# A Mamba-2 layer and a mixture of experts on one core: u transposed kept in SBUF, dt computed token-major, the router product folded into out_proj

## The chip, the core and the metric

The kernel runs on one core of a Trainium2 chip, in fp32. The metric is the device time of one execution in microseconds (us), as the median of several; lower is better. Five engines work side by side and meet by semaphores: TensorE (PE in the profile, its weight loads PEld), VectorE (DVE), ScalarE (ACT), GpSimd (POOL) and SyncE (SP), the last of which only issues DMAs here. ACT and POOL have DMA queues too.

## The reference, cut to what matters

```python
# u: (2, 2048, 256). Layer 1, a Mamba-2 block
zxbcdt = u @ in_proj_w                      # z (512), xBC (768), dt (8)
dt = softplus(zxbcdt[..., -8:] + dt_bias)
xBC = silu(causal_conv4(xBC) + conv_bias)   # x (512), B (128), C (128)
A = -exp(A_log)
y = ssd(x * dt, A * dt, B, C) + D_param * x # state space scan, decay per head
y = y * silu(z)
y = y * rsqrt(mean(y**2) + eps) * norm_weight
x1 = layernorm(u + y @ out_proj_w)
# Layer 2, top-1 mixture of 8 experts
logits = x1 @ Wr                            # (4096, 8)
p, e = max and argmax of softmax(logits)
ffn = p * (gelu(x1 @ W1[e] + b1[e]) @ W2[e] + b2[e])
out = layernorm(x1 + ffn)
```

## The kernel before

The 4096 tokens are 32 chunks of 128, chunk c from batch c % 2. Each engine has a program of its own, written out by hand in the order in which it is to run, and waits on counters of the others. There are five stages.

**The dt stage** (`pre_steps`). The decays of all chunks are needed ahead of the loop. For 16 pairs of tiles SP loads u (L352, four buffers, so it waits for the transposes of four pairs before), PE transposes 128x128 blocks (L514), ACT copies the result to SBUF (L778), PE multiplies with the 8 dt columns of in_proj, giving 8 partitions x 256 tokens (L524), ACT copies that (L772), and PE transposes it back to token-major (L532). DVE computes softplus in two parts (L951 to L965), 20 and 12 chunks, each a series of dependent operations with one exponential of ACT's (L788) in between. Then come three products of PE's that make cumulative sums (L597 to L599), three exponentials of ACT's (L812 to L814) and a product of DVE's (L979). The large weights are loaded behind the last u.

**The step loop** (`step(t, par)`, t from 0 to 37). In step t each engine works on several chunks: chunk t gets its channel products (PE L583, 24 records) and conv taps (ACT L804 the last tap, DVE L992 the other three, 18 operations); chunk t-1 its decay matrix (POOL L429 builds the masked operand, PE L655, ACT exponentials L862, DVE L1008), the transposes of x (PE L664, ACT L868), z (PE L676, ACT L879) and x times dt (DVE L1016); chunk t-2 its y product (PE L637, L640, DVE L1025, L1037, L1046, L1054) and state (PE L699, POOL L435, DVE L1059); chunk t-3 its transposes of y (PE L690, ACT L895) and its mean square (ACT L886, POOL L441, L444); chunk t-4 out_proj (PE L614), residual (DVE L1033) and layernorm (DVE L1042, L1050, POOL L450 and L452 for the root, DVE L1068, which writes x1; SP L369 stores it). The next chunk of u is loaded again (SP L375), transposed (PE L565) and copied with its halo of three tokens (ACT L828, L830). x1 of chunk t-5 is transposed (PE L569), copied (ACT L824), multiplied with the router weights one step on (PE L624, 8 columns) and copied to `logits` (DVE L1063). ACT issues the loads of experts 0 to 4 in steps 0 to 4 and those of 5 to 7 in step 35.

**Routing** (DVE L1086 to L1169 with some help) makes softmax, argmax, the position of each token in blocks of 128 tokens of one expert, and per-block lists of row numbers. **The expert blocks** (39 of them) gather x1 rows from DRAM, transpose them (PE L734), multiply with W1 and W2 (PE L745, L757), and scatter the result rows.

## Time and profile before

| | us |
|---|---|
| median of 3 runs | 803.76 (800.38 to 803.97) |
| profiled execution, its own time | 801.41 |
| its span, first to last instruction | 799.6 |
| PE busy | 729.3 (91%) |
| DVE busy | 525.6 (66%) |
| ACT busy | 446.3 (56%) |
| POOL busy | 425.3 (53%) |
| dt stage, to the first conv tap | 0 to 53.25 |
| step loop with its tail, to the first operation of routing | 53.25 to 464.67 |
| routing, to the first product of the expert blocks | 464.67 to 501.6 |
| expert blocks and end | 501.6 to 799.6 |

Busy times are sums over instructions, and a busy PE is not PE at its peak, since its matmuls are pipelined and their ends modelled: the distance between starts says more. "Idle before" stands in square brackets behind a row, with the instruction that ended it. PEclk is the clock of TensorE that was granted, 1.00 being the higher of its two levels, 2.4 GHz, and 0.50 the lower, 1.2 GHz.

### The profile page before, as it was taken

How to read it: one execution, taken by the hardware profiler on the slowest of the kernel's cores; microseconds unless marked ns; L12 is line 12 of the kernel's file. 1: busy time of each engine (PE TensorE's matmuls, PEld its weight loads, DVE VectorE, ACT ScalarE, POOL GpSimd, SP SyncE). 2: the span in 40 equal slices, each digit the busy share in tenths (PEclk: the TensorE clock that was granted, in tenths of full speed). 3: DMA queues.
4: the chain of work that ended last, by engine and by line, in shares of the span. 5: the costliest groups of instructions: out<-in, count | busy, mean ns of one | idle time of the engine just before them, and what ended most of it. 6: DMA issues, size and time to landing. Idle time of an engine off the chain costs nothing. (4 is left out here: it accounts for less than half of the span.)

```text
span 799.6 us, 15705 instructions
## 1 busy us (share of the span) xinstructions
PE 729.3 (91%) x5224; PEld 605.1 (76%) x5224; DVE 525.6 (66%) x1418; ACT 446.3 (56%) x1065; POOL 425.3 (53%) x471
## 2 busy tenths in 40 slices
PE   6967999999999999999999624999999999999993
PEld 3545777887787787787786413899999999999992
DVE  0366999999999999999997568244444444444441
ACT  3447877887887888888886210333333333333330
POOL 0015677677677687686686307244444444444422
PEclk9989999999999999999999955899999999999997
DMA  5637601101101101101100470011101110111100
GB/s 140 196 104 245 224 21 41 36 25 41 35 28 41 35 27 41 34 28 41 34 22 21 145 271 9 31 41 40 37 27 38 41 40 28 39 41 36 27 8 0
DMA packets 35135, 47.20 MB, mean 59 GB/s; under 512 B 5133, under 2 KB 30225, under 8 KB 34930
## 3 DMA queue, kind: packets, MB, share of 16 engines
q1 hardware_dynamic: 20818, 20.12, 8.4%
q10 hardware_dynamic: 10496, 16.78, 6.0%
q0 software_dynamic: 3744, 9.31, 3.8%
q8 instruction: 44, 0.72, 0.4%
q14 instruction: 33, 0.27, 0.1%
HBM read 37.80 MB, written 9.31 MB: 59 GB/s over the span
## 5 line engine op out<-in xcount | busy, mean ns | idle before, releaser
L992 DVE SCALAR_TENSOR_TENSOR arena<-bank,arena 128x128 f32<-128x128 f32 x576 | 154.2, 343 | 6.7 <-ACT arena L804 6.6
L745 PE MATMUL bank<-arena 128*128 128x128 f32 x1248 | 148.1, 277 | 0.3 <-issue 0.3
L429 POOL TENSOR_TENSOR one_pass<-arena 128x1024 fp32r<-128x1024 f32 x64 | 120.0, 1896 | 51.2 <-DVE arena L979 51.2
L745 PEld LDWEIGHTS bank<-arena 128*128 128x128 f32 x1248 | 144.9, 194 | 0.7 <-issue 0.6
L757 PE MATMUL bank<-arena 128*128 x624 | 141.0, 379 | 0.0
L927 ACT ACTIVATE arena<-bank,arena 128x128 f32<-128x128 f32 x312 | 88.9, 368 | 85.2 <-PE bank L745 85.2
L757 PEld LDWEIGHTS bank<-arena 128*128 128x128 f32 x624 | 115.6, 190 | 14.1
L583 PEld LDWEIGHTS bank<-arena 128*128 128x128 f32 x768 | 93.5, 194 | 19.6 <-issue 13.9
L583 PE MATMUL bank<-arena 128*128 128x131 f32 x768 | 94.5, 280 | 4.7 <-DVE arena L992 2.6
L1195 DVE TENSOR_TENSOR arena<-bank,arena 128x256 f32<-128x256 f32 x39 | 16.6, 425 | 117.3 <-PE bank L757 117.3
L419 POOL TENSOR_TENSOR arena<-arena 128x512 f32<-128x512 f32 x32 | 33.5, 1046 | 96.8 <-ACT arena L868 96.8
L919 ACT COPY arena<-bank 128x256 f32<-128x256 f32 x39 | 14.5, 373 | 124.7 <-PE bank L734 124.7
L493 POOL TENSOR_SCALAR arena<-arena 128x1 f32<-128x1 f32 x39 | 8.9, 229 | 138.6 <-DVE arena L1204 138.6
L804 ACT ACTIVATE arena<-bank,arena 128x128 f32<-128x128 f32 x192 | 70.3, 458 | 3.1 <-PE bank L583 2.7
L614 PE MATMUL bank<-arena 128*128 128x256 f32 x256 | 61.0, 380 | 2.8 <-DVE arena L1063 2.8
L479 POOL DMA_INDIRECT arena<-x_rows,arena x39 | 57.3, 1470 | 10.9 <-issue 7.9
L676 PE MATMUL bank<-arena 128*128 128x512 f32 x128 | 60.3, 593 | 0.0
L1182 DVE COPY arena<-arena 128x2048 f32 x39 | 47.6, 1221 | 11.0 <-PE bank L745 10.0
L614 PEld LDWEIGHTS bank<-arena 128*128 128x128 f32 x256 | 46.1, 190 | 9.8 <-issue 3.5
L895 ACT COPY arena<-bank 128x512 f32<-128x512 f32 x32 | 18.8, 587 | 56.2 <-PE bank L690 56.2
L486 POOL DMA_INDIRECT out<-arena x39 | 40.7, 1043 | 17.7 <-issue 10.1
L1008 DVE TENSOR_TENSOR arena<-bank,arena 128x512 f32<-128x512 f32 x64 | 41.2, 686 | 4.4 <-ACT bank L862 1.7
(168 smaller groups left out, 1284.8 us busy)
## 6 DMA issues: line engine op xcount, KB each, us to landing
arena<-in_L_ffn_W ACTq DMA_DIRECT2D x16, 1024.0 KB, 7.8
arena<-in_L_attn_u SPq DMA_DIRECT2D x64, 128.0 KB, 2.2
arena<-in_L_attn_u SPq DMA_DIRECT2D x16, 256.0 KB, 2.8
x_rows<-arena SPq DMA_DIRECT2D x32, 128.0 KB, 1.7
arena<-in_L_attn_in_proj_w SPq DMA_DIRECT2D x1, 1280.0 KB, 5.8
arena<-in_L_ffn_b SPq DMA_DIRECT2D x1, 1024.0 KB, 10.4
arena<-x_rows,arena POOLq DMA_INDIRECT x39, 3.4
out<-arena POOLq DMA_INDIRECT x39, 2.5
```

The source lines that it names most:

```text
L429: pool.tensor_tensor(ub[part], heads(values, c, P), masks[:, M_LE, :].unsqueeze(1) .broadcast_to([P, NH, P]), ALU.mult).then_inc(q_ub, 1)
L479: pool.indirect_dma_start(xg[c % ROWS], None, x1_rows[:, :], bass.IndirectOffsetOnAxis(ap=idx_i[:, c:c + 1], axis=0), bounds_check=limit_i ...
L583: mm = pe.matmul(conv_in(m, 0, HALO + P), w_in[:, k, lo:lo + P], uT[p][:, k, :], start=(k == 0), stop=(k == KD - 1))
L614: mm = pe.matmul(bank[3][:, 0:D], yT[:, k, :], w_out[:, k, :], start=(k == 0), stop=(k == KI - 1))
L676: mm = pe.matmul(bank[2][:, :], uT[p][:, k, HALO:], w_in[:, k, 0:DI], start=(k == 0), stop=(k == KD - 1))
L745: mm = pe.matmul(bank[(1, 6)[p] + m // 4][:, (m % 4) * P:(m % 4 + 1) * P], w1_cur[p][:, k, m * P:(m + 1) * P], xgT[p][:, k, :], start=(k = ...
L757: mm = pe.matmul(bank[3 + p][:, 0:D], hT[p][:, k, :], w2_sb[:, bass.ds(e, 1), k, :] .rearrange("p o d -> p (o d)"), start=(k == 0), stop=( ...
L804: mm = act.activation(cv[p][:, m, :], conv_in(m, HALO, P), ACT.Identity, bias=cb_sb[:, m:m + 1], scale=cw_sb[:, m, HALO:TAPS])
L927: mm = act.activation(hT[p][:, m, :], bank[(1, 6)[p] + n][:, (m % 4) * P:(m % 4 + 1) * P], ACT.Gelu, bias=b1_cur[p][:, m:m + 1])
L992: dve.scalar_tensor_tensor(out=cv[p][:, m, :], in0=conv_in(m, k, P), scalar=cw_sb[:, m, k:k + 1], in1=cv[p][:, m, :], op0=ALU.mult, op1=AL ...
L1008: dve.tensor_tensor(em[p][:, 4 * n:4 * n + 4, :], bank[5 + n][:, :].rearrange("p (h l) -> p h l", h=4), cbm[p].unsqueeze(1).broadcast_to([ ...
L1182: dve.tensor_copy(w1_cur[p].rearrange("p k f -> p (k f)"), w1_sb[:, bass.ds(e, 1), :, :] .rearrange("p o k f -> p (o k f)")).then_inc(g_cu ...
```

## The change

What it does, in the order of the program:

- All 16 pairs of u have a buffer of their own (in the space of experts 0 to 3), so SP issues their loads without a wait; the identity is loaded first, the rest of the constants and the large weights behind u.
- PE transposes each pair once. ACT copies the even pairs and the last ones, DVE the odd ones below 12, into `uT`: four quarters that hold u transposed, with halo, for all chunks (in the space of experts 4 and 5). The loop's products read it there; L565, its load and its two copies are gone.
- dt comes out token-major: the weights are 64 columns of u transposed, twice per tile (the upper and the lower half of the array's columns), the moving operand is the 16 columns of dt and router weights together. The copy to 8 partitions and the transposes back (L532) are gone. The parts of softplus are now 24 and 8 chunks, and the second exponential stands on ACT behind the scaling of out_proj and the first channels' evacuation.
- The router: logits = rstd * (u @ Wr + rms * (y @ (out_proj_w @ Wr)) - mean * colsum(Wr)). The u @ Wr part comes with dt; out_proj_w @ Wr is computed once ahead of the loop and stands as 8 more columns in `w_out`, so that the out_proj product has 264 columns; DVE adds it to `logits` in the loop, and the last two terms are three operations on all logits ahead of routing. The transposes of x1, their copy, the router product and the copy of logits are gone, and the loop has 37 steps, not 38.
- Experts 0 to 3 are issued in steps 0 to 3, expert 4 in step 18, half of 5 in step 26, the other half in step 34, 6 and 7 in step 35.

```diff
-            def products(pair, r):
-
...
-                by_k = pre_uT[r % 2].rearrange("p (b k) t -> p k b t", b=NB)
-                for k in range(KD):
-                    mm = pe.matmul(bank[3 + r % 2][0:NH, 0:NB * P], w_in[:, k, NPROJ - NH:NPROJ], by_k[:, k, :, :],
-                                   start=(k == 0), stop=(k == KD - 1))
...
+            def dt_products(pair):
+
+                uT_ready(pe, pair)
+                part = pair * NB >= PARTS[1][0]
+                for c in range(pair * NB, pair * NB + NB):
+                    at = (c - PARTS[part][0]) * DTR
+                    for k in range(KD):
+                        for lo in range(0, P, HD):
+                            mm = pe.matmul(bank[(2, 6)[part]][lo:lo + HD, at:at + DTR], u_cols(c, k, HALO + lo, HD),
+                                           w_dtr[:, k, :], start=(k == 0), stop=(k == KD - 1))
                 mm.then_inc(s_pre_dt, 1)
...
-            def out_and_logits(t, par):
+            def out_product(t, par):
                 c, p = t - 4, par
                 if on(c):
 
 
                     wait(pe, q_yte, c + 1)
-                    wait(pe, q_r, 3 * (c - 1) + 1)
-                    wait(pe, q_lge, c - 2)
+                    wait(pe, q_r, 4 * (c - 1) + 2)
                     for k in range(KI):
-                        mm = pe.matmul(bank[3][:, 0:D], yT[:, k, :], w_out[:, k, :], start=(k == 0), stop=(k == KI - 1))
+                        mm = pe.matmul(bank[3][:, 0:D + NE], yT[:, k, :], w_out[:, k, :], start=(k == 0), stop=(k == KI - 1))
                     mm.then_inc(q_op, 1)
-                c, p = t - 6, par
-                if on(c):
-
-                    wait(pe, q_ute, t + 1)
...
-                    for k in range(KD):
-                        mm = pe.matmul(bank[3][:, D:D + NE], x1T[:, k, :], wr_sb[:, k, :], start=(k == 0), stop=(k == KD - 1))
-                    mm.then_inc(q_lg, 1)
...
+            for pair in range(PAIRS):
+                if not by_vector(pair):
+                    act.wait_ge(s_pre_t, pair + 1)
+                    act.copy(uT[pair // Q_TILES][:, :, :, HALO + (pair % Q_TILES) * P:HALO + (pair % Q_TILES + 1) * P],
+                             bank[pair % 2][:, :].rearrange("p (b k t) -> p b k t", b=NB, k=KD)).then_inc(s_uta, 1)
+                if pair == PAIRS - 2:
+                    softplus_exp(0)
+
+            act.wait_ge(s_param2, 80)
+            for k in range(KI):
+                mm = act.activation(w_out[:, k, 0:D], w_out[:, k, 0:D], ACT.Identity, scale=nw_col[:, k:k + 1])
+            mm.then_inc(s_wout, 1)
...
             channels_out(0, 0)
+            softplus_exp(1)
...
                     wait(dve, q_op, r + 1)
-                    wait(dve, q_lg, r - 1)
                     wait(dve, q_rms, 2 * r + 2)
-                    wait(dve, s_ures[p], 8 * (r - p) + 16)
+                    dve.scalar_tensor_tensor(out=logits[:, r, :], in0=bank[3][:, D:D + NE], scalar=rms[:, p:p + 1],
+                                             in1=logits[:, r, :], op0=ALU.mult, op1=ALU.add).then_inc(q_r, 1)
+                    wait(dve, s_ures[p], 16 * (r // 2) + 16)
...
-                if on(t - 6):
-                    wait(dve, q_lg, t - 5)
-                    dve.tensor_copy(logits[:, bass.ds(t - 6, 1), :].rearrange("p o e -> p (o e)"), bank[3][:, D:D + NE]
-                                    ).then_inc(q_lge, 1)
...
+            rv(dve.tensor_tensor(lt, s_wr.unsqueeze(1).broadcast_to([P, NC, NE]), over_e(mv[:, :, 0]), ALU.mult))
+            rv(dve.tensor_tensor(logits, logits, lt, ALU.subtract))
+            rv(dve.tensor_tensor(logits, logits, over_e(rstd), ALU.mult))
             rv(dve.tensor_reduce(mx, logits, AX, ALU.max))
```

Three places show the new order. The first is PE's in the middle of the loop, from the z product of one step (L676 before, L630 now, into bank2) to the state product (L699, L657). Before:

```order
L676 MATMUL bank2<-arena 128x512 x2
L565 MATMUL bank0<-arena 128x128 x2
L569 MATMUL bank0<-arena 128x128 x2
L614 MATMUL bank3<-arena 128x256 x4
L624 MATMUL bank3<-arena 128x8 x2
L637 MATMUL bank5<-arena 64x64 x16
L640 MATMUL bank6<-arena 128x512
L690 MATMUL bank2<-arena 128x128 x4
L699 MATMUL bank4<-arena 128x512
```

And now:

```order
L630 MATMUL bank2<-arena 128x512 x2
L578 MATMUL bank3<-arena 128x264 x4
L591 MATMUL bank5<-arena 64x64 x16
L594 MATMUL bank6<-arena 128x512
L647 MATMUL bank2<-arena 128x128 x4
L657 MATMUL bank4<-arena 128x512
```

The two pairs of transposes and the router product went; the out_proj product has 264 columns; nothing changed places. The second place is DVE's in the same step, from the x times dt product (L1016, now L963) to the layernorm's last operation (L1068, now L1011). Before:

```order
L1016 TENSOR_TENSOR arena<-bank4,arena 128x512
L1025 TENSOR_TENSOR arena<-bank6,arena 128x512
L1033 SCALAR_TENSOR_TENSOR arena<-bank3,arena 128x256
L1037 TENSOR_TENSOR arena<-bank5,arena 128x512
L1042 BN_STATS arena<-arena 128x6
L1046 TENSOR_TENSOR arena<-arena 128x512
L1050 BN_AGGR arena<-arena 128x2
L1054 TENSOR_TENSOR arena<-arena 128x512
L1059 TENSOR_TENSOR arena<-bank4,arena 128x512
L1063 COPY arena<-bank3 128x8
L1068 TENSOR_SCALAR arena<-arena 128x256
```

And now:

```order
L963 TENSOR_TENSOR arena<-bank4,arena 128x512
L972 TENSOR_TENSOR arena<-bank6,arena 128x512
L978 SCALAR_TENSOR_TENSOR arena<-bank3,arena 128x8
L981 SCALAR_TENSOR_TENSOR arena<-bank3,arena 128x256
L985 TENSOR_TENSOR arena<-bank5,arena 128x512
L990 BN_STATS arena<-arena 128x6
L994 TENSOR_TENSOR arena<-arena 128x512
L997 BN_AGGR arena<-arena 128x2
L1001 TENSOR_TENSOR arena<-arena 128x512
L1006 TENSOR_TENSOR arena<-bank4,arena 128x512
L1011 TENSOR_SCALAR arena<-arena 128x256
```

The 8-column copy at the end became an 8-column multiply-add in front of the residual. The third place is ACT's ahead of the loop, all that stands between the copies of transposed u and the first expert load:

```order
L731 COPY arena<-bank0 128x4x128
L726 ACTIVATE arena<-arena 128x192
L731 COPY arena<-bank1 128x4x128
L738 ACTIVATE arena<-arena 128x256 x4
L749 ACTIVATE arena<-bank0,arena 128x128 x3
L749 ACTIVATE arena<-bank1,arena 128x128 x3
L726 ACTIVATE arena<-arena 128x64
L757 COPY arena<-bank5 128x512
L757 COPY arena<-bank7 128x512
L761 ACTIVATE arena<-bank3 128x256
```

L726 is the softplus exponential, L738 the scaling of out_proj, L749 the first channels' evacuation; before, both exponentials (L788) stood between the u copies and ahead of that evacuation (L804).

## Rows read from the trace of the kernel before

**Rows 1.** Busy time by stretch (us; x instructions), granted clock, DMA share, GB/s

```profile
core 0: us, PE busy (x) PEld busy (x) DVE busy (x) ACT busy (x) POOL busy (x), PEclk, DMA share, GB/s
7.50:31.00 23.50, 23.42 (x126) 13.56 (x127) 0.00 (x0) 10.18 (x22) 0.00 (x0) 1.00 0.46 131
31.00:39.00 8.00, 8.00 (x48) 4.74 (x46) 5.60 (x16) 3.82 (x9) 0.00 (x0) 1.00 0.90 295
53.00:101.20 48.20, 39.30 (x282) 29.66 (x282) 39.37 (x116) 38.05 (x76) 28.52 (x21) 0.93 0.70 235
101.20:426.90 325.70, 325.51 (x2567) 255.98 (x2563) 301.31 (x864) 269.12 (x565) 239.67 (x244) 1.00 0.11 33
```

**Rows 2.** Line L1016 within 101.2 to 426.8: ns min/median/max, first and last start

```profile
L1016 DVE TENSOR_TENSOR arena<-bank,arena x27: 681/685/686, 101.2 to 414.8; 128x512 f32<-128x512 f32 x27
```

**Rows 3.** Timeline of DVE in one step: start us, us, what [idle before]

```profile
249.26 0.68 DVE L1046 TENSOR_TENSOR arena<-arena 128x512 f32<-128x512 f32 x1
249.85 0.18 DVE L1050 BATCH_NORM_AGGREGATE arena<-arena 128x2 f32<-128x6 f32 x1
249.97 0.69 DVE L1054 TENSOR_TENSOR arena<-arena 128x512 f32<-128x512 f32 x1
...
251.42 0.41 DVE L1068 TENSOR_SCALAR arena<-arena 128x256 f32<-128x256 f32 x1
251.75 2.41 DVE L992 SCALAR_TENSOR_TENSOR arena<-bank,arena 128x128 f32<-128x128 f32 x9
...
257.98 0.68 DVE L1016 TENSOR_TENSOR arena<-bank,arena 128x512 f32<-128x512 f32 x1
259.41 0.69 DVE L1025 TENSOR_TENSOR arena<-bank,arena 128x512 f32<-128x512 f32 x1 [0.74 <-PE bank L640]
260.02 0.47 DVE L1033 SCALAR_TENSOR_TENSOR arena<-bank,arena 128x256 f32<-128x256 f32 x1
260.41 0.68 DVE L1037 TENSOR_TENSOR arena<-bank,arena 128x512 f32<-128x512 f32 x1
```

**Rows 4.** Softplus lines (first and last start), and the first tap's row in the timeline

```profile
L954 DVE TENSOR_SCALAR arena<-arena x2: 210/227/244, 33.6 to 43.8; 128x160 f32<-128x160 f32 x1, 128x96 f32<-128x96 f32 x1
L965 DVE TENSOR_TENSOR arena<-arena x2: 261/294/326, 39.9 to 48.8; 128x160 f32<-128x160 f32 x1, 128x96 f32<-128x96 f32 x1
53.25 4.74 DVE L992 SCALAR_TENSOR_TENSOR arena<-bank,arena 128x128 f32<-128x128 f32 x18
```

**Rows 5.** The loop's tail: one row of the waits, the rest timeline

```profile
PE bank L614 <- DVE arena L1063: 2.8, 2, 2.1
447.24 0.69 DVE L1054 TENSOR_TENSOR arena<-arena 128x512 f32<-128x512 f32 x1
457.10 0.41 DVE L1068 TENSOR_SCALAR arena<-arena 128x256 f32<-128x256 f32 x1 [0.94 <-POOL arena L452]
460.98 0.37 ACT L824 COPY arena<-bank 128x256 f32<-128x256 f32 x1 [8.51 <-issue]
464.67 0.42 DVE L1086 TENSOR_REDUCE arena<-arena 128x32 f32<-128x256 f32 x1
```

**Rows 6.** Timeline of PE in one step

```profile
254.55 0.38 PE L565 MATMUL bank<-arena 128*128 128x128 f32 x2
...
254.99 1.90 PE L614 MATMUL bank<-arena 128*128 128x256 f32 x8
256.73 0.51 PE L624 MATMUL bank<-arena 128*128 128x8 f32 x4
257.16 1.15 PE L637 MATMUL bank<-arena 128*64 128x64 f32 x32
```

**Rows 7.** POOL's L444 (all 32) and L452, DVE's L1054 (all 32)

```profile
L444 POOL TENSOR_TENSOR arena<-arena x32: 551/1012/1082, 94.6 to 449.1; 128x1 f32<-128x1 f32 x32
250.82 0.56 POOL L452 TENSOR_TENSOR arena<-arena 128x1 f32<-128x1 f32 x1
L1054 DVE TENSOR_TENSOR arena<-arena x32: 693/694/1416, 82.1 to 447.2; 128x512 f32<-128x512 f32 x32
```

**Rows 8.** Timeline of DVE in step 1

```profile
65.98 1.29 DVE L1008 TENSOR_TENSOR arena<-bank,arena 128x512 f32<-128x512 f32 x2 [1.69 <-ACT bank L862]
```

More of the change, by code:

```diff
@@ L74, in wait, with mamba_steps @@
 def wait(eng, sem, n):
-    if not isinstance(n, int) or n > 0:
+    if n > 0:
         eng.wait_ge(sem, n)
-def settled(eng, turns):
-    eng.sem_inc(turns, 1)
-def edge(eng, sem, c, n):
-    if isinstance(c, int):
-        wait(eng, sem, n)
 def on(c):
-    return not isinstance(c, int) or 0 <= c < NC
-def mamba_steps(eng, step, first):
-    lag = 6
-    for t in range(first, NC + lag):
+    return 0 <= c < NC
+def mamba_steps(step):
+    for t in range(NC + LAG):
         step(t, t % 2)
-def pre_steps(eng, pair_step, part_step):
-    pairs = NC // NB
-    for pair in range(pairs - 4):
-        pair_step(pair, pair % 4, 0)
-    part_step(0)
-    for pair in range(pairs - 4, pairs):
-        pair_step(pair, pair % 4, 1)
-    part_step(1)
 def block_steps(step, first, last):
@@ L120, in block_steps, with by_vector @@
         step(i)
+def by_vector(pair):
+    return pair % 2 == 1 and pair < PARTS[0][1] // NB
 def build(nc, u, in_proj_w, conv_w, conv_b, dt_bias, a_log, d_param, norm_w, out_proj_w,
@@ L328, in build, with rows, uT_ready, expert_dma @@
         g_out = [sem(f"rows_scattered{n}") for n in range(4)]
-        def chunk_rows(c, par):
-            return (c - par) * (P // 2) + par * L
+        def rows(c):
+            return (c // NB) * P + (c % NB) * L
         def heads(all_chunks, c, n=HD):
-            return (all_chunks[:, bass.ds(c, 1), :].rearrange("p o h -> p (o h)").unsqueeze(2)
-                    .broadcast_to([P, NH, n]))
+            return all_chunks[:, c, :].unsqueeze(2).broadcast_to([P, NH, n])
+        def uT_ready(eng, pair):
+            if by_vector(pair):
+                wait(eng, s_utv, sum(by_vector(k) for k in range(pair + 1)))
+            else:
+                wait(eng, s_uta, sum(not by_vector(k) for k in range(pair + 1)))
+        def expert_dma(eng, sem_, e, parts=(0, 1)):
+            if 0 in parts:
+                eng.dma_start(w1_sb[:, e, :, :], w1[e].rearrange("(k p) f -> p k f", p=P)).then_inc(sem_, 16)
+            if 1 in parts:
+                eng.dma_start(w2_sb[:, e, :, :], w2[e].rearrange("(k p) d -> p k d", p=P)).then_inc(sem_, 16)
+        EARLY, LATE = 16 * 11, 16 * 7
         block = ctx.enter_context(nc.Block())
@@ L528, in back @@
-            def back(pair, r, part):
-                pe.wait_ge(s_pre_pe, pair + 1)
-                for b in range(NB):
-                    mm = pe.matmul(bank[(2, 6)[part]][:, bass.ds(pair * (NB * NH) + b * NH, NH)],
-                                   pre_dtT[r % 2][0:NH, b * P:(b + 1) * P], ident[0:NH, 0:NH], start=True, stop=True)
-                mm.then_inc(s_pre_dt, 1)
-            def pre_pair(pair, r, part):
-                transposes(pair, r)
-                if not isinstance(pair, int) or pair > 0:
-                    products(pair - 1, (r - 1) % 4)
-                if not isinstance(pair, int) or pair > 1:
-                    back(pair - 2, (r - 2) % 4, part)
@@ L600, in _ @@
+            for k in range(KD):
+                mm = pe.matmul(bank[7][:, KI * NE:(KI + 1) * NE], ones, w_dtr[:, k, NH:], start=(k == 0), stop=(k == KD - 1))
+            mm.then_inc(s_wx, 1)
             pe.wait_ge(s_pre, 1)
             pe.wait_ge(s_sumx, 3)
-            pe.wait_ge(s_param2, 112)
-            pe.wait_ge(s_wout, 1)
-            def out_and_logits(t, par):
+            pe.wait_ge(s_ext, 2)
+            def out_product(t, par):
                 c, p = t - 4, par
@@ L850, in step @@
                     act.activation(touch, half_neg[:, 0:1], ACT.Exp).then_inc(q_table, 1)
-                if not isinstance(t, int) or t > 0:
+                if t > 0:
                     channels_out(t, par)
-                early = isinstance(t, int) and t <= 1
-                if early:
-                    transposed(t, par)
                 c, p = t - 1, 1 - par
@@ L887, in step @@
                                    accum_out=ssq[:, p:p + 1]).then_inc(q_sq, 1)
-                if on(t) and not early:
-                    transposed(t, par)
-                c, p = t - 3, 1 - par
-                if on(c):
                     wait(act, q_yt, c + 1)
```

386 lines of the change are left out of this document (185 added, 201 removed).

## The prediction

> **What bounds the kernel now.** I read the table by stretches first. The profiled execution (801.4 us, span 799.6) falls into a dt stage up to 53.25, a step loop whose middle runs from 101.2 to 426.9, a tail to 464.7, routing to 501.6 and the expert blocks. Neither routing nor the blocks are edited, but for three more vector operations. So three pieces can move.
>
> The loop: L1016 starts 27 times from 101.2 to 414.8, 313.6/26 = 12.06 us a step [rows 2]. TensorE (PE) is busy 325.5 of 325.7 us there [rows 1]; PE's ends are modelled, but within a step its groups also start one right behind the other. VectorE (DVE) waits once a step, at L1025: an operation of its size lets the next start 0.59 to 0.61 later (L1025 to L1033), L1025 itself starts 1.43 after L1016, held by PE's L640 [rows 3]. So PE sets the step, by some 0.8 us over DVE.
>
> The dt stage: PE walks 16 pairs of tiles, whose dt products go to 8 partitions, are copied by ScalarE (ACT) and transposed back. Then comes DVE's softplus, 43.8 to 49.05 for the last 96 elements, and 4.2 us more of sums, exponentials and one product until the first tap at 53.25 [rows 4].
>
> The tail: DVE's last x1 is ready at 457.5, yet the first reduction of routing starts at 464.67. Between them ACT's copy of x1 transposed sat 8.51 us behind ACT's own issue of expert loads [rows 5].
>
> **Part 1, the loop.** Removed from PE per step: L565 and L569 (254.55 to 254.99: 0.44) and L624 (0.43). L614 widens from 256 to 264 columns; its 8 records take 1.74, so 8 columns in 256 add 0.05. PE: 12.06 - 0.82 = 11.24 [rows 6]. ACT loses three copies; it was busy 269 of 325.7 us and waited most of the rest for PE, so that is hidden [rows 1]. SP loses one load per step, hidden.
>
> DVE: the 0.84 of waiting at L1025 can go. Added is a product of 128x8 with in-place add (no such row). Lower bound is the 0.12 between L1050's and L1054's starts, upper the 0.39 between L1033 and L1037, the same operation at 256 columns [rows 3]. I take 0.15: at 128 columns 9 of them take 2.4, 0.27 each, so about 1 ns a column, and 8 columns leave 0.15. Removed is L1063, but this gives nothing: POOL's L450 needs L1050 and runs beside L1054, which ends at 250.66; L452 follows from 250.82 to 251.38, and L1068 starts at 251.42, whatever DVE does in between [rows 3, 7]. So DVE makes 12.06 - 0.83 + 0.15 = 11.38, above PE's 11.24: **VectorE becomes the bound, 11.4 us a step**, and PE has to wait a little over 0.1 in each. So 12.06 - 11.4 = 0.65, times 27 steps (L1016 of step 4 to that of step 31): **-17.6**. Both ends: 0.82 a step if DVE hides its part (-22), 0.3 if the 8-column product costs 0.39 and PE's remaining order adds 0.1 (-8).
>
> At L444 and L450 a row shows more: L444 lasts 1.01 beside DVE's L1046 (249.26 on) and 0.55 in the tail, where no such operation runs (the shortest of 32) [rows 7]. The Trainium skill, SBUF — State Buffer, section "SBUF: two separate sides", says that a VectorE operation with two SBUF inputs and a GpSimd operation exclude one another for their whole length. This trace agrees. By that rule an earlier POOL could instead hold L1046 back; the sum by it stays at the 11.4 worked out from the rows, as long as DVE comes first.
>
> Steps 0 and 1 gain once. In step 1 ACT put the copy of u transposed ahead of the exponentials and waited for L565; DVE's L1008 waited 1.69 for these exponentials [rows 8]. Without them L1008 follows L1002: **-1.6**. Steps 2 to 4 run at 10.9 by a loop (L1016, L699, channels, L804, taps) in which nothing is edited: 0.
>
> **Part 2, the dt stage.** SP issues the identity (64 KB) and all u with no wait on PE, in 16 buffers. First transposes at about 4.3 instead of 7.6: the first u is second in SP's queue, not fifth, and lands some 3 us after its issue. A pair then costs 4 transposes (4 records in the trace, 0.42 at the 0.107 of L624's) and 16 records with 64 weight columns and 16 moving ones. Nearest is L637, weights of the same 64 columns, 32 records in 1.15, of which 0.07 is the last one's end: 0.54. If they cost as L624's, 1.7. I take L637's: 1.0 a pair. The loads allow it: 256 KB at the 285 GB/s that 131 at a share of 0.46 make is 0.9 [rows 1, 6]. Copies alternate between ACT and DVE (0.6 each) and hide.
>
> Pair 14's copy ends at about 4.3 + 15 x 1.0 + 0.9 = 20.2; ACT's first softplus exponential stands behind it. DVE from L954 to L965's end took 5.3 for 96 elements and 6.7 for 160 [rows 4], so 7.4 for 192 and 4.6 for 64. 20.5 + 7.4 = 27.9, 0.7 for the second part's first operations and the logits copy, 28.6. Its exponential now stands behind the out_proj scaling and the first channels on ACT, which want w_in: 4.2 MB of u at 285 GB/s and 2.2 MB at 328 (295 at 0.90) end at about 24 to 25, channels at 27 to 28, six evacuations at 29.3. So exponential 29.6, softplus done 34.3. Then the same 4.2: first tap at **38.5 instead of 53.25, -14.8**. The router product (20 records of 8 columns, 2 to 4 us behind the sums) ends at about 41, and ACT's next work, the first silu, waits for taps until 43: hidden; if that cover went it would cost up to 2. Ends: 36 (second exponential not held) and 45 (u at 200 GB/s: u lands at 24, w_in at 32, channels 35, softplus 41).
>
> **Part 3, the tail.** Nothing of ACT's is wanted by routing any more before its exponential. L614 in the tail waited up to 2.1 for DVE's L1063, that wait is gone [rows 5]: L614 needs only L895. From L1054's end (447.93, itself about 1 earlier, since PE drops L624 and L569 in two tail steps), L690, L895, L614 (0.6, 0.6, 1.9) and from L1033 to the last x1's end the same 2.6 put the last x1 at 453.1 instead of 457.5. Routing starts there: 464.67 - 453.15 = 11.5 earlier, less three vector operations of 256 elements at L1086's 0.42 and 0.04 between them [rows 5] = 1.4: **-10.1**. ACT issues five expert transfers there, not six, one of them a step sooner; the exponential is wanted at 455.5 and ACT should be free. If the issues back up as before, the exponential comes up to 2 late.
>
> Sum: 801.4 - 17.6 - 1.6 - 14.8 - 10.1 = 757.3 for that execution. It lies 2.4 under the median shown (803.8), of runs from 800.4 to 804.0; I forecast **758**.
>
> **Rivals.**
> (a) The dt stage is held by loads: w_in comes last in SP's queue, and the second exponential waits behind the channels. For: the 200 GB/s end. Against: 295 GB/s for the same queue from 31 to 39 [rows 1]. First tap at 45: 764.5. Chance 0.12.
> (b) The step keeps most of its 12 us: an earlier POOL operation locks out L1046 or L1054. For: L1054 lasts 1.42 at its longest, 0.69 at the median [rows 7], so 0.7 a step. Against: only early steps show it. 27 x 0.65 lost: 775; half of it: 766. Chance 0.13. By the section of the Trainium skill's SBUF page cited above, the order of the two starts alone decides it.
> (c) The halved weights cost as L624's records: 2.1 a pair, as before. Pair 14's copy at 36.7, first tap at 55: 774. Chance 0.05.
> (d) Everything less: first tap at 36, step at 11.2: 749. Chance 0.07.
> (e) The other side: PE no longer fills the step, and its granted clock falls. It was 0.93 of full from 53 to 101, where PE was busy 39.3 of 48.2, and 1.00 where it was busy throughout [rows 1]. At 1.2 GHz PE's 11.24 become 22.5, so 11.1 lost a step; four such steps of 27 eat the 44 us gained, so from some 46 us at the lower level in the loop the kernel is slower, 813 with five. Against: PE would still be busy 11.24 of 11.4. The Trainium skill, TensorE: Matmul & The Clock Gate, section "What's actually happening", has idleness halve the clock; the rows agree. Chance 0.02.
> The forecast itself has 0.61.
>
> **Numbers.** The likeliest case's own range is 752 to 765. 8 in 10 needs half of (b) and (a): 750 to 771. Within 0.5% (4 us) is what this kernel's measurement can't tell from no change; only a mixture of (a), (b) and (c) with a late tail gets there. Faster 0.96, same 0.02, slower 0.02.
>
> **What would show it.** Starts of the 128x512 xdt product 11.4 apart in the loop, DVE with no wait at the y product and PE with small ones; first tap at 38 to 39; first transposes 1.0 apart per pair; routing's first operation within 0.2 of the last x1; the expert blocks unchanged. I am wrong if the step stays above 11.7, the first tap is later than 42, or the granted clock in the loop isn't 1.00.

## The result, and the profile after

The changed kernel takes 793.42 us (median of 4 runs, 791.95 to 794.31) against 803.33 for the kernel before in the same session (4 runs): a ratio of 0.988, 95% interval 0.986 to 0.990. The forecast was 758. Of the 45 us forecast, 10 came. The profiled execution took 791.95 us, its span is 790.2.

First the same table by stretches as in [rows 1]: the dt stage, steps 0 to 3, the loop's middle, the tail.

```profile
core 0: us, PE busy (x) PEld busy (x) DVE busy (x) ACT busy (x) POOL busy (x), PEclk, DMA share, GB/s
0.00:55.50 55.50, 42.10 (x365) 35.37 (x365) 18.64 (x54) 13.48 (x29) 1.68 (x11) 0.97 0.37 122
55.50:102.60 47.10, 40.03 (x288) 30.53 (x289) 39.27 (x115) 36.15 (x70) 28.59 (x21) 0.93 0.52 179
102.60:427.00 324.40, 316.39 (x2372) 233.53 (x2372) 307.72 (x879) 255.36 (x494) 249.70 (x251) 1.00 0.11 33
427.00:464.00 37.00, 18.80 (x122) 12.42 (x120) 21.21 (x53) 8.34 (x15) 9.34 (x18) 0.78 0.57 197
```

Then four landmarks: the first conv tap (answers to [rows 4]), the taps of step 1, the 28 xdt products from step 4 to step 31 ([rows 2]), and the last x1 and the first reduction of routing ([rows 5]). The columns of the timeline are start, duration, engine, line and shapes.

```profile
55.54 4.74 DVE L939 SCALAR_TENSOR_TENSOR arena<-bank,arena 128x128 f32<-128x128 f32 x18
64.67 2.42 DVE L939 SCALAR_TENSOR_TENSOR arena<-bank,arena 128x128 f32<-128x128 f32 x9 [4.39 <-ACT arena L749]
454.50 0.42 DVE L1011 TENSOR_SCALAR arena<-arena 128x256 f32<-128x256 f32 x1 [1.00 <-POOL arena L441]
456.40 0.42 DVE L1032 TENSOR_REDUCE arena<-arena 128x32 f32<-128x256 f32 x1
```
```profile
L963 DVE TENSOR_TENSOR arena<-bank,arena x28: 676/680/685, 102.6 to 419.9; 128x512 f32<-128x512 f32 x28
```

Stage by stage, forecast and measured. **dt stage**: -14.8 forecast; the first tap came at 55.54 instead of 53.25, so +2.3. **First steps**: -1.6 forecast; from the first tap to step 4's product 47.1 instead of 48.0, -0.9. **Loop**: -17.6 forecast; 317.3 us for 27 steps instead of 325.7, 11.75 each, -8.4. **Tail**: -10.1 forecast; from step 31's product to routing's first reduction 36.5 instead of 37.8, -1.3. Together -8.3, which is 464.67 less 456.40. The rest of the 9.45 between the profiled executions (1.2) lies in routing and the expert blocks, which weren't studied.

**The dt stage.** Two pairs in TensorE's timeline, both from inside the unbroken stretch that starts at 10.4 us:

```profile
34.68 1.04 PE L511 MATMUL bank<-arena 128*64 128x16 f32 x16
35.65 1.12 PE L499 MATMUL bank<-arena 128*128 128x128 f32 x4
36.70 1.04 PE L511 MATMUL bank<-arena 128*64 128x16 f32 x16
...
40.55 5.20 PE L525 MATMUL bank<-arena 128*128 128x131 f32 x24
45.58 1.03 PE L548 MATMUL bank<-arena 128*128 128x128 f32 x8
```
One pair every 2.02 us, not 1.0, and nothing is waited for in between. The PEclk column says 0.97 for this stage, but in this trace the first clock record stands at the stage's end, and ahead of it the column shows full speed by default. The same holds for the 1.00 of the first two stretches in [rows 1]. The durations tell the level. The kernel before, in its dt stage:

```profile
9.45 1.88 PE L524 MATMUL bank<-arena 128*8 128x256 f32 x4
...
13.50 0.66 PE L514 MATMUL bank<-arena 128*128 128x128 f32 x4
14.09 1.03 PE L524 MATMUL bank<-arena 128*8 128x256 f32 x4
```
The same four transposes took 0.66 there and take 1.12 here. There the first four dt products took 1.88 and the later ones 1.03, so its clock rose between them. Here it rises only at the stage's end, during the channel products of step 0 (L525): the eight products behind them take 1.03, as in fill once below (1.04), whose clock was up.

**The loop.** Two consecutive steps, VectorE first, then GpSimd:

```profile
246.59 0.68 DVE L994 TENSOR_TENSOR arena<-arena 128x512 f32<-128x512 f32 x1
247.30 0.69 DVE L1001 TENSOR_TENSOR arena<-arena 128x512 f32<-128x512 f32 x1
...
249.39 0.42 DVE L1011 TENSOR_SCALAR arena<-arena 128x256 f32<-128x256 f32 x1 [0.79 <-POOL arena L441]
249.72 2.42 DVE L939 SCALAR_TENSOR_TENSOR arena<-bank,arena 128x128 f32<-128x128 f32 x9
...
260.77 0.41 DVE L1011 TENSOR_SCALAR arena<-arena 128x256 f32<-128x256 f32 x1 [0.16 <-POOL arena L441]
261.10 2.41 DVE L939 SCALAR_TENSOR_TENSOR arena<-bank,arena 128x128 f32<-128x128 f32 x9
```
```profile
246.75 0.56 POOL L431 TENSOR_SCALAR arena<-arena 128x1 f32<-128x1 f32 x1
247.40 1.00 POOL L434 TENSOR_TENSOR arena<-arena 128x1 f32<-128x1 f32 x1
...
251.47 1.04 POOL L409 TENSOR_TENSOR arena<-arena 128x512 f32<-128x512 f32 x1 [2.12 <-ACT arena L812]
...
258.31 0.19 POOL L431 TENSOR_SCALAR arena<-arena 128x1 f32<-128x1 f32 x1
...
263.40 1.04 POOL L409 TENSOR_TENSOR arena<-arena 128x512 f32<-128x512 f32 x1 [2.67 <-ACT arena L812]
```
Steps take 11.38 and 12.1 us in turn. In the short one VectorE has almost no wait, as forecast. In the long one x1 (L1011) waits 0.79 for GpSimd's last power. The rows show two reasons. Each of two tiny operations of GpSimd (L431, L434) overlaps an addition or a product of two SBUF tensors on VectorE and takes 0.4 to 0.5 longer: 0.56 against 0.19, 1.00 against 0.55 at the shortest of 32. In the short step only the second is held (L431 0.19, L434 1.10). And GpSimd's chain (from L409) is released by ScalarE's copy of the transposed x (L812) 1.75 us behind VectorE's first taps in the short step (251.47 and 249.72) and 2.30 behind them in the long one (263.40 and 261.10). This 0.55 is most of the difference between the two waits. No run removes one of the two reasons alone, so the share of each is worked out and not shown.

**The tail.** VectorE's last two residual additions, with the issues of expert weights (ACTq) and of u and x1 (SPq) around them:

```profile
440.64 0.38 ACTq L328 DMA_DIRECT2D arena<-in_L_ffn_W  x1
...
441.02 0.33 SPq L366 DMA_DIRECT2D x_rows<-arena  x1
...
443.40 0.48 DVE L981 SCALAR_TENSOR_TENSOR arena<-bank,arena 128x256 f32<-128x256 f32 x1 [2.28 <-DMA arena<-in_L_attn_u]
...
446.40 0.33 SPq L371 DMA_DIRECT2D arena<-in_L_attn_u  x1
...
452.33 0.49 DVE L981 SCALAR_TENSOR_TENSOR arena<-bank,arena 128x256 f32<-128x256 f32 x1 [4.66 <-DMA arena<-in_L_attn_u]
```
Routing does start right behind the last x1, as forecast. But the last x1 waited 6.9 us in two places for u. Ahead of the second, two small transfers were late one after the other: u's buffer is free only when the store of x1 issued at 441.02 has landed, and the load behind it was issued at 446.40, 5.4 us later; stores land 1.7 us after their issue at the median of 32.

### The profile page after: what moved, and what is told of

Read it like the earlier page. It is cut to its first block and busy times, and to the rows that moved or that the text cites. A ratio compares the mean times of both kernels' runs of the same rounds, so it can differ in the third digit from the quotient of the medians.

```text
span 790.2 us, 15102 instructions
## 1 busy us (share of the span) xinstructions
PE 710.9 (90%) x5124; PEld 585.3 (74%) x5124; DVE 531.4 (67%) x1428; ACT 416.9 (53%) x957; POOL 429.3 (54%) x471
## 5 line engine op out<-in xcount | busy, mean ns | idle before, releaser
L865 ACT ACTIVATE arena<-bank,arena 128x128 f32<-128x128 f32 x312 | 89.2, 369 | 83.8 <-PE bank L700 83.8
L525 PEld LDWEIGHTS bank<-arena 128*128 128x128 f32 x768 | 94.5, 196 | 17.9 <-issue 14.5
L525 PE MATMUL bank<-arena 128*128 128x131 f32 x768 | 95.4, 281 | 2.9 <-DVE arena L939 2.8
L409 POOL TENSOR_TENSOR arena<-arena 128x512 f32<-128x512 f32 x32 | 33.4, 1042 | 83.3 <-ACT arena L812 83.3
L749 ACT ACTIVATE arena<-bank,arena 128x128 f32<-128x128 f32 x192 | 72.3, 457 | 7.7 <-PE bank L525 4.5
L578 PE MATMUL bank<-arena 128*128 128x264 f32 x256 | 63.9, 392 | 3.5 <-DVE arena L981 3.5
L630 PE MATMUL bank<-arena 128*128 128x512 f32 x128 | 60.3, 593 | 0.0
L473 POOL DMA_INDIRECT out<-arena x39 | 40.8, 1046 | 17.7 <-issue 10.1
L591 PEld LDWEIGHTS bank<-arena 128*64 128x64 f32 x1024 | 32.5, 137 | 16.8 <-DVE arena L955 11.1
```

The costliest lines, as they stand in the source:

```text
L473: pool.indirect_dma_start(out, bass.IndirectOffsetOnAxis(ap=idx_i[:, c:c + 1], axis=0), yo[c % 4], None, bounds_check=limit_out, oob_is_er ...
L525: mm = pe.matmul(conv_in(m, 0, HALO + P), w_in[:, k, lo:lo + P], u_cols(c, k, 0, HALO + P), start=(k == 0), stop=(k == KD - 1))
L578: mm = pe.matmul(bank[3][:, 0:D + NE], yT[:, k, :], w_out[:, k, :], start=(k == 0), stop=(k == KI - 1))
L630: mm = pe.matmul(bank[2][:, :], u_cols(c, k, HALO, P), w_in[:, k, 0:DI], start=(k == 0), stop=(k == KD - 1))
L749: mm = act.activation(cv[p][:, m, :], conv_in(m, HALO, P), ACT.Identity, bias=cb_sb[:, m:m + 1], scale=cw_sb[:, m, HALO:TAPS])
L865: mm = act.activation(hT[p][:, m, :], bank[(1, 6)[p] + n][:, (m % 4) * P:(m % 4 + 1) * P], ACT.Gelu, bias=b1_cur[p][:, m:m + 1])
```

## The experiments

All are edits of the changed kernel; ratios are to the kernel before, with 95% intervals, and "beside the changed kernel" means its 793.4. The kernel before was timed again beside every experiment. Its median lay between 801.2 and 802.2 there, against 803.3 beside the changed kernel, so a difference to 793.4 is uncertain by some 2 us; the ratios and the traces say more.

### The dt stage: clock, weights or waits

**Whole weights.** The halving undone:

```
-for lo in range(0, P, HD):
-    mm = pe.matmul(bank[..][lo:lo + HD, at:at + DTR], u_cols(c, k, HALO + lo, HD), w_dtr[:, k, :], ...)
+mm = pe.matmul(bank[..][:, at:at + DTR], u_cols(c, k, HALO, P), w_dtr[:, k, :], ...)
```


> The dt products with all 128 tokens of a chunk as one weight (4 products a pair, not 8 of 64 tokens), all else as in the changed kernel. Theory (the clock): in the dt stage TensorE runs at its lower level, transposes 1.12 us and products 1.04 us for each of 16 pairs, and 16-column products never lift it; halving the number of products takes 0.3 to 0.5 us off a pair, the transposes stay at 1.12, first tap 5 to 8 us earlier (48 to 51 us). Rival (the halved weights are what is slow, at full clock): transposes 1.12 here too but pairs fall to about 1.5 us. Rival (copies or loads hold the pairs): the period stays 2.02 and the first tap 55.5. A price of the halving alone is read from the products' time a pair.

798.92 us (7 runs), ratio 0.996 [0.995, 0.997], 5.5 us worse; my expectation had the wrong sign.

```profile
13.77 1.09 PE L499 MATMUL bank<-arena 128*128 128x128 f32 x4
14.66 1.73 PE L510 MATMUL bank<-arena 128*128 128x16 f32 x8
```
The pair takes 2.46 us: 8 records of 128 weight columns last 1.73 where 16 records of 64 last 1.04. Halving the weights is a gain, even at this clock level; it isn't what went wrong.

**Fill once.** Ahead of the second pair, where TensorE waited 3.24 us for ScalarE's first copy:

```
 pe.wait_ge(s_wdt, 32)
+for _ in range(3):
+    pe.matmul(bank[3][:, :], ident, pre_u[0].rearrange("p b d -> p (b d)"), start=True, stop=True)
```


> Three products of 512 columns into a bank that nobody uses, placed where TensorE waits 3.2 us for the first copy (7.2 to 10.4 us); the rest is the changed kernel. Theory (the clock, which small products do not lift but do not lose either): the three take up to 5 us, then the pairs run at 1.0 us instead of 2.02, a clock record appears ahead of 20 us, first tap at 41 to 45 us, 782 us in all. Rival (the small products lose the clock again): the pairs fall to about 1 us for some microseconds and go back to 2.02, first tap 53 to 58. Rival (the products or copies are slow by themselves): 2.02 us a pair throughout and the first tap 2 us later than 55.5.

**Fill each.** The same, and one such product of 128 columns in every later pair.

> As the run with three filling products, and one more filling product of 128 columns in each pair. Theory (the clock): the filler costs 0.2 us a pair at the higher level; if one lift holds, the first tap is 3 us later than with three fillers alone; if the small products lose the clock, this one keeps it: 1.2 us a pair, first tap 44 to 48 us. Rival (the products are slow by themselves): 2.2 to 2.4 us a pair, first tap 59 to 62 us.

Fill once: 782.91, ratio 0.977 [0.976, 0.979], 10.5 us better than the changed kernel by doing more work. Fill each: 786.29, 0.981 [0.979, 0.982]; its first tap is at 47.58. Fill once's timeline of TensorE and its first tap:

```profile
7.11 4.00 PE L536 MATMUL bank<-arena 128*128 128x512 f32 x6
11.04 0.65 PE L511 MATMUL bank<-arena 128*64 128x16 f32 x16
11.62 0.66 PE L499 MATMUL bank<-arena 128*128 128x128 f32 x4
12.21 0.65 PE L511 MATMUL bank<-arena 128*64 128x16 f32 x16
```
```profile
43.95 4.74 DVE L941 SCALAR_TENSOR_TENSOR arena<-bank,arena 128x128 f32<-128x128 f32 x18
```
A pair now takes 1.16 us, to the last. Three products lifted the clock for the whole stage; the small ones kept it. The fill in each pair only cost time: 3.6 us at the first tap.

**Exponential later.** ScalarE's exponential of A_log, which waits for its load to 9.6 us, moved from ahead of ScalarE's first copy to behind its third.

> The exponential of A_log, which waits for its load until 9.6 us ahead of ScalarE's first copy, is moved behind ScalarE's third copy; all else as in the changed kernel. Theory: TensorE's 3.2 us wait ahead of the second pair goes, the first tap comes 2.5 to 3.2 us earlier (52.5 us), 790.5 us in all; if the clock also depended on that wait, pairs fall to 1.0 us and the first tap to about 40 us. Rival (the loads of u hold the pairs): the wait becomes one for a load and the first tap stays above 54.5 us.

790.52, 0.987 [0.985, 0.989], 2.9 us better by the medians and 1 by the ratios; first tap at 52.52, 3.0 earlier, the wait of 3.24 less a little. Transposes stay at the lower level (median record 421 ns, where fill once has 273). So the wait alone explains 3 us and no part of the clock.

**Early fill.** With the exponential later, the fills in the waits for u's first loads, on a tensor of ones (7 products of 128 columns ahead of the first transposes, 3 ahead of the second).

> The exponential of A_log behind ScalarE's third copy, as before, and ten filling products of 128 columns where TensorE waits for its first two loads of u (from 1.3 us on), on a tensor of ones. Theory (the clock is lifted by the larger products, and the wait for the first loads gives room for them at no cost): pairs run at 1.17 us from the third on, the first tap comes at 39 to 42 us, 778.5 us in all. Rival (ten small fills do not lift the clock): pairs at 2.02 us, first tap 52.5, 790.5 us.

**Early fill and gap.** The same and two products of 512 columns ahead of the fifth pair's transposes.

> The run with the early fill, which had the higher clock from 5 us and lost it at 12.7 us, just behind the wait for the fifth load of u (0.64 us of idle time or more ahead of the transposes at 10.4 us), and in this run two filling products of 512 columns stand in that wait. Theory (a wait costs the clock and the small products don't win it back): pairs stay at 1.17 us to the end, first tap at 38.5 to 41 us, 776 to 779 us in all, and its runs lie closer together than the 11 us of that run. Rival (the small products lose the clock by themselves after a while, wait or no wait): the pairs go back to 2.02 us, first tap above 45 us.

Early fill: four runs of 777.45, 780.37, 786.12 and 788.69, ratio 0.976 [0.969, 0.982]; too scattered to place more closely (778.5 was expected). The profiled one (786.12) shows what can happen; the two quickest weren't traced:

```profile
9.11 0.65 PE L511 MATMUL bank<-arena 128*64 128x16 f32 x16
10.40 0.66 PE L499 MATMUL bank<-arena 128*128 128x128 f32 x4 [0.64 <-DMA arena<-in_L_attn_u]
...
12.14 0.65 PE L511 MATMUL bank<-arena 128*64 128x16 f32 x16
12.72 1.09 PE L499 MATMUL bank<-arena 128*128 128x128 f32 x4
```
The higher level is there from about 6 us, TensorE waits once for a load, and at 12.7 the level is lost and not won back in 21 us of unbroken small products. With the gap filled: 779.51, 0.974 [0.972, 0.976], four runs within 2.7 us, pairs of 1.16 to the end and the first tap at 41.34, 0.3 past what I gave for it. These two products close the gap and are wide ones too, so the pair of runs doesn't tell which of the two keeps the level.

Early fill's trace also has clock records, which show what the changed kernel's column hid. Early fill's table by stretches, then the changed kernel's:

```profile
20.00:30.00 10.00, 10.00 (x102) 8.16 (x102) 2.61 (x7) 1.76 (x3) 0.00 (x0) 0.50 0.37 111
```
```profile
20.00:30.00 10.00, 10.00 (x101) 8.16 (x100) 1.56 (x3) 1.76 (x3) 0.00 (x0) 1.00 0.38 121
```
The same 10 us of the same work hold 102 records at a recorded 0.50 and 101 at a printed 1.00: the changed kernel's dt stage ran at 1.2 GHz.

**Wide moving.** The kernel before had made its dt product with 8 weight columns and 256 tokens moving. Here the changed kernel does so with its 16 columns, a copy by ScalarE and transposes back:

```
+mm = pe.matmul(bank[3 + pair % 2][0:DTR, 0:NB * P], w_dtr[:, k, :], uT[..][:, :, k, at:at + P], ...)
+mm = pe.transpose(bank[(2, 6)[part]][:, at:at + DTR], pre_dtT[..][0:DTR, b * P:(b + 1) * P], ident[0:DTR, 0:DTR])
```


> The dt and router products of a pair are made as the kernel before made its dt product: the 16 weight columns held, 256 tokens moving, the result copied by ScalarE and transposed back; the rest is the changed kernel. Theory (products with many moving columns lift the clock, those with 16 do not): a clock record or transposes of 0.66 us appear by 16 us, and pairs take 2.0 to 2.2 us at the higher clock, since they hold more work; first tap 52 to 55 us, 790 to 794 us in all, so the same time by another road. Rival (the stage stays at the lower clock for another reason, such as the loads of all u together): transposes stay at 1.12, pairs take 3.0 to 3.6 us, first tap above 66 us, 805 us.

794.06, 0.990 [0.987, 0.992].

```profile
13.13 1.89 PE L511 MATMUL bank<-arena 128*16 128x256 f32 x4
...
15.27 0.78 PE L501 MATMUL bank<-arena 128*128 128x128 f32 x4
15.98 1.04 PE L511 MATMUL bank<-arena 128*16 128x256 f32 x4
...
17.18 0.66 PE L501 MATMUL bank<-arena 128*128 128x128 f32 x4
```
With no fill at all the clock rises during the fourth pair. Pairs take 1.78 us for more work (2.0 to 2.2 expected); VectorE's first tap (57.07) is later than I gave, as ScalarE's first exponential now stands behind all copies. This undoes the change directly: with the wide products back (and their copies and transposes), the clock rises as it did in the kernel before. The products that the change removed had stood where the clock rose.

### The first steps

**Router product early.** Its transposes, products and copies moved ahead of the sums over chunks. The edit does one thing more: ScalarE's second softplus exponential now stands ahead of the first channels' evacuation, not behind it.

> The product of out_proj and the router weights, its transposes and its copies are moved ahead of the sums over chunks; nothing is added or removed. Theory (that product, 53.9 to 58.6 us at TensorE's lower clock, holds ScalarE's copies and with them ScalarE's first part of step 1): VectorE's wait of 4.39 us ahead of the taps of step 1 falls under 1 us, the first tap stays between 54.5 and 56 us, the third step starts 3 to 4 us earlier, 789.5 us in all. Rival (something else is late in step 1, such as TensorE's own products at the lower clock): the wait stays above 3 us and the time at 793.

789.35, 0.984 [0.983, 0.986]. The total is as expected and the reason is not: the wait ahead of step 1's taps is still 3.54 of 4.39.

```profile
55.77 4.47 PE L525 MATMUL bank<-arena 128*128 128x131 f32 x23 [3.57 <-DVE arena L941]
```
TensorE's channels of step 1 wait for the taps that free their banks, and then run mostly at the lower level. The kernel before did much the same in its step 1:

```profile
56.98 4.13 PE L583 MATMUL bank<-arena 128*128 128x131 f32 x24 [0.46 <-ACT arena L830]
61.68 2.42 DVE L992 SCALAR_TENSOR_TENSOR arena<-bank,arena 128x128 f32<-128x128 f32 x9 [3.68 <-ACT arena L804]
```
So of the 4.39 the kernel before had 3.68, and 0.85 goes with the router product: in the changed kernel ScalarE's copies of it and its next table load (1.28 us from 59.93) end after the taps, at 61.2, and here they are done before. The first tap is 2.3 us earlier (53.20), but not for the router product: 1.28 of it is the load of A_log, which happened to land earlier in this execution (ScalarE's exponential of it starts at 8.33, not 9.61), and the rest is the softplus exponential, for which VectorE waited 1.30 in the changed kernel and doesn't here. How much of the 4 us each is worth isn't separated.

### The loop

**x1 later.** In VectorE's program x1 of a chunk moved behind the next step's first nine taps:

```
+r, p = t - 5, 1 - par
+if on(r):
+    wait(dve, q_rstd, 2 * r + 2)
+    dve.tensor_scalar(u_res[p], u_res[p], mv[:, r, 0:1], rstd[:, r:r + 1], ALU.subtract, ALU.mult)
```


> VectorE writes x1 of a chunk in the next step, behind that step's first nine conv taps, so that no conv tap stands behind GpSimd's last operation; all else as in the changed kernel. Theory (a ring over two steps: VectorE's taps, TensorE, ScalarE's copies, GpSimd's chain and x1's wait for it): the waits of 0.8 and 0.16 us go and every step takes 11.3 to 11.45 us, 27 steps 308 us instead of 317.3, 783 us in all. Rival (GpSimd's long chain slows the loop by itself, or TensorE's transposes of y do): steps keep alternating at a mean of 11.7 us, 792 us.

**x times D last.** GpSimd's product of x and D moved from the head of its step to its end.

> GpSimd's product of x and D (1.04 us) is moved from the head of its step to its end, so that the two powers x1 and the logits wait for come 1 us earlier; no work is removed. Theory (the ring goes through GpSimd's chain): the waits of 0.8 and 0.16 us go, steps of 11.4 us, 783 us. If instead the lock between GpSimd's small operations and VectorE's additions of two SBUF tensors is what costs, the moved product now falls beside those additions: VectorE's two additions go from 0.68 towards 1.1 us each, steps 11.6 to 12.0. Rival (the chain does not matter): mean 11.75, 792 us.

**Both.**

> Both moves in the loop together: x1 behind the next step's first nine taps, and GpSimd's product of x and D at the end of its step. Theory (moving that product cost 10 us because x1, 1.13 us instead of 0.41, waited for GpSimd's hold on the shared port): here x1 takes 0.41 to 0.48 again, steps 11.35 to 11.5 us, 783 to 787 us in all. Rival (GpSimd's order itself costs, through what waits for xD or xdd): steps 11.8 or more, 795 us or more.

x1 later: 786.34, 0.981 [0.978, 0.983], 3 us short of what I gave. From one x times dt product to the next it is 11.3 and 11.65 us in turn, 11.5 on the mean, and 0.29 of VectorE's time in every other step is a wait for ScalarE. x times D last: 803.04 (10 runs), 1.002 [1.000, 1.003], 9.6 us worse than the changed kernel by an order alone. Both: 785.53, 0.980 [0.978, 0.983]. The x1 operation of x times D last, and below it GpSimd's moved product:

```profile
252.11 1.13 DVE L1012 TENSOR_SCALAR arena<-arena 128x256 f32<-128x256 f32 x1 [0.16 <-POOL arena L437]
```
```profile
252.04 1.04 POOL L442 TENSOR_TENSOR arena<-arena 128x512 f32<-128x512 f32 x1
```
GpSimd starts 0.07 ahead, and x1 takes 1.13 instead of 0.41. Every step pays: 12.08 us, none of 11.38. My expectation had looked for this at the two additions; it came at x1. With x1 away from it (Both):

```profile
L949 DVE TENSOR_SCALAR arena<-arena x32: 402/406/1124, 109.7 to 447.4; 128x256 f32<-128x256 f32 x32
```
x1 is back at 406 ns (median of 32) and the 10 us are gone, with GpSimd's order kept; its product then runs beside VectorE's taps, which read one operand from PSUM and keep their 2.42. The Trainium skill, SBUF — State Buffer, section "SBUF: two separate sides", has whichever of the two starts first keep the shared ports for its whole length, against VectorE's operations with two SBUF inputs and its faster modes alike; these runs agree in both directions, 0.4 to 0.5 on GpSimd and 0.7 on VectorE. Whether x1 is in one of the faster modes the rows don't show: alone it takes 0.42, as long as an addition of two tensors of its size (L1029, 0.42).

### The tail

**Late loads.** The last five loads of expert weights (5 MB) issued when u's last rows have landed:

```
+if t == NC + 4:
+    for par_ in range(2):
+        act.wait_ge(s_ures[par_], 16 * NC // 2)
+    expert_dma(act, s_late, 5, (1,)); expert_dma(act, s_late, 6); expert_dma(act, s_late, 7)
```


> The last five loads of expert weights (5 MB) are issued only when the last two rows of u have landed for the residual; all else as in the changed kernel. Theory (these loads stood ahead of u's in the queues): the waits of 2.28 and 4.66 us ahead of the last two residual additions fall under 0.5 us, the last x1 comes 5 to 7 us earlier (448 to 450 us), the loads land by 477 us and the expert stage does not wait for them, 786.5 us in all. Rival (the weights then arrive late for the experts): the tail is shorter, the expert stage starts no earlier, 792 us. Rival (u's loads are late since the store of x1 ahead of them is): the waits stay.

786.39, 0.980 [0.979, 0.982].

```profile
445.72 0.48 DVE L980 SCALAR_TENSOR_TENSOR arena<-bank,arena 128x256 f32<-128x256 f32 x1 [1.08 <-DMA arena<-in_L_attn_u]
...
447.88 0.41 DVE L1010 TENSOR_SCALAR arena<-arena 128x256 f32<-128x256 f32 x1 [0.99 <-POOL arena L441]
...
453.98 0.42 DVE L1034 TENSOR_REDUCE arena<-arena 128x32 f32<-128x256 f32 x1 [3.33 <-ACT arena L845]
```
The waits fall from 6.9 to 1.08 (under 0.5 expected), the store of x1 ahead of the last load lands within 2.0 us where it took 5.4, and the last x1 starts 27.3 us behind step 31's product instead of 34.6. Part goes again: ScalarE's exponential for routing now stands behind ScalarE's own issues, and VectorE waits 3.33 for it where it waited 0.55.

### All together

> Together: three filling products ahead of the second pair, the exponential of A_log later, the router product early, x1 in the next step, the last expert loads late. Theory: the gains add where they lie in different stages. From the changed kernel's 793.4 us: 10.5 for the clock, 2 for the router product (its step is faster at the higher clock), 7 for x1, 6.6 for the loads: 767 us. The exponential adds nothing here, since the fills stand in its wait. Rival (gains of one stage are eaten by the next, as the loop's start depends on ScalarE whichever way): 773 us or more.

> As the other combination, with the fills in the waits for the first loads of u and for the fifth, not ahead of the second pair. If the clock holds through the pairs it is 3 to 4 us faster than the other combination, 763 us; if it is lost at a wait, 2 to 8 us slower, and its runs differ from each other by more than 3 us.

With the fill ahead of the second pair: 769.42 (5 runs), ratio 0.960 [0.959, 0.961]. With the fills in the waits and the gap: 767.14 (5 runs, 766.15 to 767.39), 0.957 [0.956, 0.958]. This version beats the kernel before by 34 us (801.2 beside it) and the changed kernel's 793.4 by 26. Both are 2 to 4 us short of what I gave; the late exponential of routing (3.32 in the second) is in both.

## Why the prediction was wrong, point by point

The prediction named three signs of being wrong. Two came: the step above 11.7 (11.75) and the first tap later than 42 (55.54). The loop's granted clock is 1.00, as forecast.

**dt stage, forecast -14.8, measured +2.3: this step failed, at the price of a pair.** I took the durations of L637 and L624 in the loop [rows 6], all of them from a stretch at the full clock, and put them where the clock had still to rise. The clock was weighed only for the loop, as rival (e), with "PE would be busy" as the argument. In the dt stage TensorE is busy without a gap from 10.4 us on, and at 1.2 GHz to the last pair (40.5) all the same. Had the level been the upper one, a pair costs 1.16 (1.0 forecast) and the first tap comes at 41.3 (38.5 forecast): so of the 17 us missed some 14 are the clock and the wait for A_log that the fills cover, and some 3 are mostly the pair's price: 0.16 in each of 16. That part was priced from the wrong row: I put four transposes at 0.42 by L624's records, but the same four took 0.59 from start to start in the kernel before (13.50 to 14.09); the products were priced right, 0.54 against 0.58. At the lower level rival (c)'s 2.1 a pair and first tap at 55 came out, by another mechanism than its own: the run with whole weights shows that halving pays. A wait of 3.24 for A_log's load on ScalarE wasn't seen either: the change issues that load behind four pairs of u, at 4.70 instead of 2.19. It is worth 3.0. Rival (a), the loads, played no part; no wait for w_in appears.

The Trainium skill, TensorE: Matmul & The Clock Gate, section "What's actually happening", sets the clock by how busy the engine has been. In the changed kernel TensorE is without a gap for 30 us (10.4 to 40.5), transposes and products of 16 columns in turn, and stays at the lower level (1.12 and 1.04 us), while the same rows last 0.66 and 0.65 in fill once. Here page and measurement differ, and the measurement decides. That an idle gap costs the level fits early fill (lost 2.3 us behind a wait of 0.64), but isn't shown.

**First steps, -1.6 forecast, -0.9 measured.** The 1.69 that L1008 waited is gone, as forecast. But the wait ahead of step 1's taps grew from 3.68 to 4.39. The step that failed is "hidden" for the router product: it took 4.3 us behind the sums, not 2 to 4, and ScalarE reached its first silu 0.9 us after the taps allowed it. The run that moved the product puts this at 0.85, inside the "up to 2" that the prediction gave for it.

**Loop, forecast 11.4, measured 11.75.** VectorE's sum was right: 11.38 in the short steps, the 8-column product 0.13 where I had 0.15, and TensorE has waits. What failed is the sentence that L1063's removal "gives nothing" and that x1 follows from L452 "whatever DVE does": VectorE, with its own wait gone, now reaches its additions earlier against GpSimd, in every other step early enough to hold it twice. Rival (b) named the lock and gave half of it 0.13 together with the whole; half came (9.2 of 17.6 lost), but with the roles exchanged: VectorE's two operations keep their 0.68 and 0.69, and GpSimd's are held. What the runs show is that x1's wait for GpSimd's last power costs the 0.25; the lock's share in it is worked out. x1 later wins 0.25 a step back; the last 0.1 to 11.4 is about ScalarE's 0.29 in every other step.

**Tail, forecast -10.1, measured -1.3.** Routing behind the last x1: right, within 0.1. The last x1 ends 27.7 behind step 31's product with the loads out of the way, where the forecast had 453.1 - 426.9 = 26.2; in the changed kernel it is 35.0. The step that failed is the one I didn't take: I counted ScalarE's issues and not what their bytes do to the two small loads of u and the store of x1 among them. The sum for 453.1 doesn't come out either: 446.9 and the terms given there, 0.6, 0.6, 1.9 and 2.6, make 452.6.

**Rivals (d) and (e)** didn't come: the loop's clock is 1.00. The chance of 0.02 for the clock was given for the wrong stage.

Still open: whether the clock is lost at every wait or only at some (early fill's runs differ by 11 us with one and the same program), what in the gap's fill keeps it, and the 1.2 us in the stages that weren't edited.

## What to carry to other kernels

A duration read at the full clock may be moved only to a place where the clock is full; at a kernel's start, look at what TensorE did before its clock rose, and whether the change takes just that away. A few filling products in a wait that is there anyway bought 10 us here. When an engine's slack grows, its neighbours' order of starts shifts, and where VectorE and GpSimd exclude one another, a GpSimd operation that started 0.07 us ahead cost VectorE 0.7 in every step; place long GpSimd operations beside VectorE's PSUM work. Small loads on the critical path belong ahead of large prefetches.

## What the runs showed of the hardware

- Transposes, and products of 64 weight columns and 16 moving ones, in turn and back to back for 30 us ran at 1.2 GHz to the end; behind three products of 512 moving columns the same 15 pairs ran at 2.4 GHz. In the kernel before and in wide moving the clock rose while transposes and products of 256 moving columns ran in turn.
- Eight records of 128 weight columns with 16 moving took 1.73 us, sixteen of 64 took 1.04, both at 1.2 GHz; at 2.4 GHz the sixteen took 0.65, less than half saved.
- The granted clock of a stretch ahead of the trace's first clock record is no measurement: 1.00 stood over rows that ran at half.
- An operation of VectorE with one SBUF tensor as input (256 columns, 0.41 us) took 1.13 beside a GpSimd product that had started 0.07 us earlier.
- A load of 128 KB, landed 2.1 us after its issue at the median of 32, was issued at 446.40 behind 4 MB of weights and its reader started at 452.33. A store of 128 KB issued among them landed after 5.4 us, against 1.7 at the median.
